# Products of the identity in the matrix engine's waits

### What does this kernel compute?

```python
x = x + tanh(g_xattn[0]) * xattn0(layernorm(x), ctx, ctx, mask)   # A: softmax(x ctxT / 4), masked, times ctx
x = x + tanh(g_ffn[0])   * ffn0(layernorm(x))                     # B: U1 V1, gelu, U2 V2 (128 -> 512 -> 128)
x = x + tanh(g_xattn[1]) * xattn1(layernorm(x), ctx)              # C: 16 heads, strided keys and values
x = x + tanh(g_ffn[1])   * block(layernorm(x))                    # D, below
# block: y1 = LN1(x + self_attention(x))   4 heads of 32, over the 32 sequences
#        y2 = LN2(y1 + mixture(y1))        8 experts, w1 and w2 without an activation, top 1 with a capacity
```

### What does the change do?

It adds matrix products of the 128x128 identity with itself, whose results are written to a PSUM bank that the next real product overwrites or that is free, and read by nobody. They stand ahead of the steps (12), in steps 0 to 2 ahead of the scores and of the transposes of stage A (2 each), ahead of each group of head products (14, 4, 4 and 4) and ahead of the output projection (8). In the heads the wait for the transposed probabilities moves behind them, and ahead of the last 8 a wait for the first three groups' results is added.

```diff
+            def keep_busy(bank, n):
+
+                for _ in range(n):
+                    mm(ps[:, bank, 0:P], ident[:, :], ident[:, :])
+
             pe.wait_ge(ident_ready, 2)
+            keep_busy(6, 12)
             for s in range(STEPS):
...
                 if has(s - S_SCORE_A):
+                    if s < S_PV_A:
+                        keep_busy(6, 2)
                     scores_a(s - S_SCORE_A)
                 if has(s - S_XB):
                     x_transposes(B, s - S_XB)
                 if has(s):
+                    if s < S_PV_A:
+                        keep_busy(6, 2)
                     x_transposes(A, s)
...
             def head_values(g):
 
-                pe.wait_ge(pdT_ready, g + 1)
                 if g == 0:
                     pe.wait_ge(vd_ready, G - 1)
                     pe.wait_ge(vd3_ready, 1)
...
                     pe.wait_ge(sd_shifted, G)
                 else:
                     pe.wait_ge(od_ready, g - 1)
+                keep_busy(4 - g % 2 * 4, 14 if g == 0 else 4)
+                pe.wait_ge(pdT_ready, g + 1)
                 for i in range(TG):
...
             for g in range(G):
                 head_values(g)
+            pe.wait_ge(od_ready, G - 1)
+            keep_busy(4, 8)
             pe.wait_ge(od_ready, G)
             pe.wait_ge(od_half_ready, 1)
```

### Where does the old version spend its time?

One profiled execution on the slowest core, in us unless ns is written; L12 is line 12 of the kernel. 1 busy time (PEld: TensorE's weight loads), 2 busy tenths in 40 slices (PEclk: granted clock), 3 DMA queues, 4 the chain that ended last, 5 costly groups with the idle time before them and its releaser, 6 DMA issues.

```text
span 217.4 us, 3760 instructions
## 1 busy us (share of the span) xinstructions
PE 162.9 (75%) x1379; PEld 127.8 (59%) x1379; DVE 157.6 (72%) x488; ACT 92.3 (42%) x196; POOL 88.7 (41%) x97
## 2 busy tenths in 40 slices
PE   0249978999949995559876966459967989999800
PEld 0135553587728593257552855349957978999800
DVE  2596595377797778999775687526972377699994
ACT  2135558724331643223875234770841036448200
POOL 2223235063266407736647013002489102448561
PEclk9999999999988999967998895555995699999985
DMA  4999960000000000000000000000000000000131
GB/s 137 244 248 315 423 207 2 0 3 0 0 0 5 0 0 5 0 0 0 3 0 0 2 3 3 0 0 3 0 0 0 3 0 0 2 5 0 48 95 49
DMA packets 9363, 9.80 MB, mean 45 GB/s; under 512 B 1145, under 2 KB 8257, under 8 KB 9089
## 3 DMA queue, kind: packets, MB, share of 16 engines
q1 hardware_dynamic: 9346, 9.58, 14.4%
HBM read 8.53 MB, written 1.05 MB: 44 GB/s over the span
## 4 chain that ended last, share of the span: by engine, by line
PE 40%; DVE 36%; ACT 8%; POOL 7%; issue 5%; DMA 2%; SPq 1%; DVEq 0%; POOLq 0%; ACTq 0%
PE ps L636 36%; DVE xn L992 9%; DVE stats L980 6%; POOL rstd L331 4%; ACT xT L522 3%; DVE mv L984 3%; PE ps L647 3%; DVE ctxv L992 2%; DMA hT<-in_mask 2%; ACT prob L491 2%; DVE x L1092 1%; DVE x L1190 1%; POOL xn L431 1%; POOL ctxv L430 1%; DVE prob L1087 1%
## 5 line engine op out<-in xcount | busy, mean ns | idle before, releaser
L331 POOL TENSOR_TENSOR rstd<-veps,minus_half 128x4 f32<-128x4 f32 x19 | 19.4, 1023 | 67.8 <-DVE veps L987 67.8
L992 DVE TENSOR_SCALAR xn<-x,mv,rstd 128x128 f32<-128x128 f32 x64 | 37.0, 683 | 10.5 <-POOL rstd L331 10.5
L636 PE MATMUL ps<-wc,ctxT 128*128 128x128 f32 x256 | 33.6, 290 | 0.6 <-ACT vmT L610 0.6
L636 PEld LDWEIGHTS ps<-wc,ctxT 128*128 128x128 f32 x256 | 31.4, 202 | 1.6 <-issue 0.8
L647 PE MATMUL ps<-ident,xn 128*128 128x128 f32 x64 | 12.5, 329 | 18.8 <-DVE xn L992 18.8
L980 DVE BATCH_NORM_STATS2 stats<-x 128x6 f32<-128x128 f32 x96 | 20.9, 280 | 4.3 <-DMA x<-in_x 3.6
L647 PEld LDWEIGHTS ps<-ident,xn 128*128 128x128 f32 x64 | 8.3, 165 | 23.0 <-DVE xn L992 13.8
L1238 DVE COPY_PREDICATED vmT<-kept,ps 128x256 f32<-128x256 int16 x56 | 19.3, 436 | 3.3 <-PE ps L636 2.0
L469 ACT ACTIVATE xT<-ps 128x512 f32<-128x512 f32 x12 | 7.2, 597 | 29.1 <-PE ps L647 29.0
L636 PE MATMUL ps<-xT,f 128*128 128x512 f32 x32 | 15.2, 598 | 1.1 <-ACT vmT L441 0.9
L636 PEld LDWEIGHTS ps<-f,hT 128*128 128x128 f32 x128 | 15.1, 195 | 1.5 <-issue 1.5
(11 more groups left out here) (141 smaller groups left out, 335.6 us busy)
## 6 DMA issues: line engine op xcount, KB each, us to landing
w1T<-in_w1b SPq DMA_DIRECT2D x1, 2064.0 KB, 9.4
w2s<-in_w SPq DMA_DIRECT2D x1, 2048.0 KB, 14.3
x<-in_x SPq DMA_DIRECT2D x4, 256.0 KB, 5.1
ctxv<-in_ctx SPq DMA_DIRECT2D x8, 128.0 KB, 4.9
ctxT<-in_ctx_cols SPq DMA_DIRECT2D x4, 256.0 KB, 5.8
out<-xn SPq DMA_DIRECT2D x4, 256.0 KB, 2.3
wT<-in_xattn_w SPq DMA_DIRECT2D x1, 256.0 KB, 7.0
ipT<-in_self_w SPq DMA_DIRECT2D x1, 256.0 KB, 5.0
```

The lines of the kernel that those rows point to most:

```text
L331: nc.gpsimd.tensor_tensor(rstd[:, grp(g)], veps[:, grp(g)], minus_half[:, :], ALU.pow).then_inc(rstd_ready[s], 1)
L636: return nc.tensor.matmul(o, lhsT, rhs, start=start, stop=stop)
L992: ins = nc.vector.tensor_scalar(dst[:, t, :], src[:, t, :], mv[:, t, 0:1], rstd[:, t:t + 1], ALU.subtract, ALU.mult)
```

### How fast was the old version?

| | |
|---|---|
| time, median of 3 runs | 218.5 us |
| profiled execution, its time | 220.12 us |
| its span | 217.4 us |
| busy PE, DVE, ACT, POOL | 162.9, 157.6, 92.3, 88.7 us |
| share of the chain that ended last: PE, DVE, ACT, POOL | 40%, 36%, 8%, 7% |
| mean granted clock of PE | 0.881 |
| DVE, start of group 0 and of group 1 after the output projection | 148.34 and 150.47 us |

### What did the forecast say?

The prediction took the matrix engine's waits and half clock in the first steps and heads to decide. Heads -0.6 us and first steps -0.6 us net summed to -1.2 us: 217.3 us, between 214.6 and 219.5 us.

### Did it help?

Run time went up by 0.67%.

The kernel after took 221.16 us (median of 20 executions, 217.95 to 224.56), the kernel before 218.56 us (20 executions, 216.49 to 223.13). The ratio is 1.0067, 95% interval 1.0035 to 1.0100: slower by about 1.5 us (0.0067 x 218.56). Executions of one kernel scatter by several microseconds, and the ratio leaves out those more than 1.5% above the fastest of their kernel, which is why it is smaller than the ratio of the medians of all executions, 1.0119. Over the 20 executions of the kernel after, the mean granted clock is 0.922 in the fastest and 0.893 in the three slowest; a trace shows one execution of these.

What follows compares the result with a forecast made beforehand.

Steps and rivals of the forecast that it cites:

- the price of a product: Added 128x128 products: each a quarter of a 128x512 one, 0.23 us at half clock and 0.12 at full.
- The +0.9 us put on the four: First steps: the four added products of step 2 stand on the chain and cost +0.9 us at half clock.
- full clock three microseconds early: First steps: transposes, scores and key products from 18.84 us get 1.5 to 2.5 us shorter; a bit over half; -0.6 net.
- probably wasted: First steps: the early products end near 5 us, and 3.5 us of idle time after them probably wastes them.
- I expected -0.6 us: Heads and output projection: the net effect of the added products there, -0.6 us.
- 1.0 us off the chain: Heads, group 0: 14 products fill about 1.7 of 3.4 us; clock probably still full for its products, saving 1.0 us.
- 0.4 us paid for the eight products: Ahead of the output projection: eight added products cost about 0.4 us at half clock.
- The strongest way to slower: Clock rises and falls unmoved; products on the chain in step 2 and ahead of the projection add 1.3 us: 219.8 us.

### Why was the prediction wrong?

The prediction was 217.3 us, faster by 1.2; the kernel became slower by 1.5 us by the ratio 1.0067 (2.6 us by the medians, 221.16 against 218.56).

- **The main cause.** The four products in step 2 of the first steps, added ahead of the scores and of the transposes of stage A (the first attention), stand between the transposes of the probabilities and the first key and value products, where PE is the chain and ran at half clock. They took 1.06 + 1.22 us. With these four alone the kernel took 1.0059 of the time before (+1.3 us); without them the rest of the change took 0.9986, against 1.0067 with them. In the traces, the way from those transposes to the first product of the values is 6.1 us on average in the five kernels without the four and 7.4 us in the four kernels with them.
- **The step that failed: the price of a product.** I took a group of four 128x512 matmul entries in the trace for four products and a quarter of one of them as the price of a 128x128 product, 0.23 us at half clock and 0.12 at full. But each float32 product is two entries, so that group is two products; added products of 128x128 took 2.02/4 = 0.50 us each at half clock and 2.05/8 = 0.26 at full. The +0.9 us put on the four was really about 2.0 us of PE time, of which 1.3 to 1.8 us stayed by the ratios.
- **The second step that failed: full clock three microseconds early as more likely than not.** I weighed a saving of 1.5 to 2.5 us at a bit over half and booked -0.6 us net of the +0.9. That sum is not right by its own terms: a bit over half of 2.0 us, less 0.9, is -0.2 us, which would have made the forecast 217.7. In the trace after, the early products did raise the speed (four transposes in 0.66 us instead of 1.09), but in time in which PE was not on the chain. PE then waited 3.02 us, the granted clock fell in that wait (0.54 in 15.00 to 15.50 us), and at 15.69 us PE ran at half speed. The key and value products took 2.60 instead of 3.61 us: 1.0 us back, less than the four cost. The 12 ahead of the steps alone gave 1.0001, no change within 0.9 us, and the prediction had called them probably wasted.
- **The heads.** I expected -0.6 us: 1.0 us off the chain as the first group of head products would run at full speed, and 0.4 us paid for the eight products ahead of the output projection. The products for the heads and the projection alone gave 0.9940, -1.3 us. The interval of that (0.4 to 2.2 us) holds the forecast, so the sign is shown and the size is not told apart. The parts, from the traces before and after: on the chain group 0 took 1.22 us instead of 2.13, since the 14 products filled 3.39 us and not 1.7; group 1 ran in 1.17 us instead of 2.09, off the chain. The clock fell just after the start of group 2, so the four products ahead of group 3 took 2.02 us at half speed with PE on the chain, and the way from group 2 to the start of the projection grew from 6.37 to 6.87 us. The eight took 2.05 us and not 0.4, but ended only 0.3 us after the last copy that the projection waits for. VectorE's first add came 1.30 us after the projection's start instead of 2.02, and VectorE then set the pace at 2.13 us a group, as forecast. That last gain can't be credited to the eight: with the products of the first steps alone it was 1.33 us, and the projection took 4.34 us.
- **What the prediction did not have.** It treated the rest of the kernel as unmoved. In the trace after, the head scores ended 1.3 us later than the delay of the steps explains, as the self-attention products ahead of them ran longer at half clock (24 entries of the values in 4.06 us, 3.24 before; granted clock at half from about 117.4 to 124.3 us, before from 117.9 to 121.3), and the experts gave up another 1.0 us. Neither is shown to come from the change: with the heads' products alone, where the program up to the heads is that of before, the clock stayed at full through the same products. In the six traces with products in the heads the way from the last transposes to the experts' first wait was 12.2 us on average, in the four without them 11.3, but 11.49 with the heads' products alone.

The strongest way to slower in the prediction was the right one in kind: products on the chain and clock edges that do not help. Its 1.3 us stand close to the measured 1.5 by luck, as it had the products at half their price and left out both the heads' gain and the loss in other stages. Its 219.8 us also lay outside the range of the prediction, which ended at 219.5.

What stays open: the parts do not add. First steps alone 1.0052 and heads alone 0.9940 would make 0.9992, the whole was 1.0067; by the medians of all executions 1.0064 and 0.9914 would make 0.9977, the whole was 1.0119. Heads with the four products of step 2 made 1.0150 (1.0126 by the medians, from six executions), heads with the 12 made 0.9939. So the excess appears where the four and the heads' products stand together, and more is lost there than the 2.0 us of PE time of the four: from 0.9940 to 1.0150 it is 4.6 us. The two traces of such kernels with four products in step 2 both show the longer stretch at half clock in the self-attention values, but that stretch lies ahead of the heads' products, there is one trace of each, and this stretch changes length between kernels with the same program ahead of it. Nothing run here says why the two should meet.

The profile of the kernel before shows PE's half speed before 22.4 us with a granted clock of 1.00 beside it, and the speed rises at places that no instruction of the program marks: the key and value products of step 2 took 3.61, 3.62, 3.29, 3.03, 2.75 or 2.60 us in kernels that differ little ahead of them. The 3.61 us (before) and the 3.29 us (heads' products alone) have the same program ahead of them. The Trainium skill, in "TensorE: Matmul & The Clock Gate", section "What's actually happening", has it that the monitor of activity runs freely and is not reset when a kernel starts; the scatter of these durations agrees with that.

### What carries over to other kernels?

Work that keeps the matrix engine's clock up is free only if it ends before what the engine waits for is there; a product put behind a wait, ahead of the next product of the chain, is paid for on the chain, and at half clock at double the price (0.50 us here instead of 0.26). Some of it can come back where it pushes the work behind it past the rise of the clock (1.0 of 2.0 us here). Price such a filler from an entry of the same type and count how many entries one product makes. Judge each place by itself: here one place lost 1.3 us, one gained 1.3 us and one did nothing, and together they read as one small loss. Then time them together as well, since here the whole lost more than its parts. A faster stretch in one trace is not the work of the products next to it until a kernel without them shows it slower.

### What was not expected of the hardware?

- One float32 product stands as two matmul entries in the trace: 56 added products appear as x112, with 18.2 us of busy time.
- In the stretch from the probabilities' transposes to the first values, twice as many added products took little more where the clock rose by their end: with four it was 7.4 us, with eight 7.81 us in the one trace. Whether the kernel's time goes the same way is open (ratio 1.0008, by the medians 1.0174, where the whole change has 1.0119).
- In the kernel before, the granted clock reads 1.00 at 8.69 us while the four entries of the transposes take 1.09 us; at full speed they take 0.66 us, at the same reading. The speed there has to be read from durations.
